# Chunk steps of a bidirectional Mamba layer: one stream's product on GpSimd, a state update in two operations, decays between the two halves of the scores

## The chip, the cores and the metric

The kernel runs on the 8 cores of one Trainium2 chip, each with eight of the 64 images; the cores exchange nothing in the part that is described here. Each core has a matrix engine (TensorE, PE in the profile, with its weight loads as PEld), VectorE (DVE), ScalarE (ACT), GpSimd (POOL) and SyncE (SP), which only issues transfers. The metric is the device time of the slowest core in microseconds (us). Before the change it is 689.55 us, the median of 3 runs (688.67 to 690.82).

## What is computed

The reference normalizes an image, adds a convolutional LSTM that runs over its columns, turns the result into 1024 tokens of 64 channels, adds a Mamba-like layer in both directions over the tokens, and then a mixture of experts. The change touches only the Mamba layer. Cut to its core:

```
def _ssd(xh, dt, A, Bm, Cm):                      # per direction and image
    xdt = xh * dt[..., None]
    dA = dt * A
    Acs = jnp.cumsum(dAc, axis=2)                 # within a chunk of tokens
    Lmat = jnp.exp(_segsum(dAc.transpose(0, 1, 3, 2)))
    Y_diag = jnp.einsum('bcln,bcsn,bchls,bcshp->bclhp', Cc, Bc, Lmat, xc)
    decay_st = jnp.exp(Acs[:, :, -1:, :] - Acs)
    states = jnp.einsum('bcln,bclh,bclhp->bchpn', Bc, decay_st, xc)
    chunk_decay = jnp.exp(Acs[:, :, -1])
    def step(carry, inp):
        st, dec = inp
        new = st + carry * dec[:, :, None, None]
        return (new, carry)
    _, prev = jax.lax.scan(step, init, (states, chunk_decay))
    Y_off = jnp.einsum('bcln,bchpn,bclh->bclhp', Cc, prev, jnp.exp(Acs))
    return (Y_diag + Y_off).reshape(b, l, h, p)
y  = _ssd(...) + xh * D[None, None, :, None]
yg = y * jax.nn.silu(z)
```

The kernel uses its own chunk of 128 tokens; the sum over chunks gives the same function.

## The kernel before

A core first runs the LSTM for all eight images (to about 200 us), and then works on four pairs of images. For each pair there is a front part (projections, causal convolutions, and the experts of the pair before), and then a **chunk stage**. In a chunk stage there are four streams q (two directions times two images) and eight chunks k (`NCH`); the bidirectional streams go over the chunks in opposite order, so `chunk(q, k)` is k or 7 - k. Stages 1 to 3 carry work of the next pair "behind" them: its layer norm and transposes are called by `begin(behind, quarter)` at fixed quarters of a step (a step has four). Stage 4 carries none.

Every engine has its own queue in a fixed order, written out by hand; semaphores such as `exp_done` or `m_done` count finished operations. For one chunk of all streams the work is:

- TensorE, `decays` (L677) and then the masks (L681): the segment sums of a chunk into four PSUM banks, 128x512 each. L677 may overwrite the banks only when the four exponentials of the chunk before have read them (`exp_done`).
- ScalarE, L984: four exponentials, PSUM to `LMS[k % 2]` in SBUF.
- TensorE, `scores` (L694): C times B of a chunk, in two halves e (two streams each) into one PSUM bank. The first half waits for the products of the chunk before (`m_done`).
- VectorE, `times_scores` (L1316): four products of the exponentials with the scores, in place in `LMS`.
- TensorE, `within` (L706): the product with x of the chunk; `states` (L726): the chunk's contribution to the state; `carried` (L715): the product with the state from before.
- VectorE: the skip connection (L1334) for two streams, then the state updates of these two (L1343; copies at k = 0, L1341), and the same for the other two. `ST` holds the state, and `ELAST` the decay of a whole chunk.
- GpSimd: `XDEC` (L1427, the decayed x of the next chunk) and the gate's product (L1443), which waits for the skips.

Chunk k's `within` waits for the products of chunk k; the scores of chunk k + 2 and the decays of chunk k + 3 are issued in the same step k. So TensorE runs, in step k: within(k), states(k), carried(k), scores(k + 2), decays(k + 3). On VectorE a step has the four products of chunk k + 1, with parts of the next pair's layer norm between them (L1100, L1106 in step 2), and then the skips and updates of chunk k. ScalarE's square of the layer norm (L816) stands ahead of the exponentials of chunk 4.

## Time and profile before

| | before |
|---|---|
| median of 3 runs | 689.55 us |
| profiled execution | 686.8 us |
| its span (slowest core, 3) | 685.0 us |
| spans of the 8 cores | 675.4 to 685.0 us |
| mean granted TensorE clock, core 3 | 0.886 |
| busy on core 3: PE | 543.7 us (79%) |
| PEld | 341.7 us (50%) |
| DVE | 443.2 us (65%) |
| ACT | 321.3 us (47%) |
| POOL | 211.1 us (31%) |

The profile is of one execution, on the slowest core; what stands in rows or in this table is from it. "PEclk" is the clock that TensorE was granted, as a share of full speed (2.4 GHz; the lower level is 1.2 GHz). In a timeline row the first number is the start, the second the time from the first start to the last end of the group, and the bracket is the idle time of the engine ahead of it and what ended it. Busy shares are means over parts of the program with different limits.

### The profile page before, as it was taken

To read this page: it belongs to the slowest core of one execution; us is meant where nothing else is said; L and a number is where in the kernel's file an instruction comes from. 1 tells how busy PE (TensorE), PEld (TensorE's weight loads), DVE (VectorE), ACT (ScalarE), POOL (GpSimd) and SP (SyncE) were. 2 spreads that over 40 slices of the span, in tenths; PEclk is the share of its full clock that TensorE was granted. 3 is DMA by queue.
4 is the path that set the end of the run, shared out by engine and by line. 5 is a ranking of instruction groups with operands and counts; after the bars stand their busy time and mean duration, and the time that the engine had idled before them with its cause. 6 is when DMAs were issued, how large, how long until landed. Compare 5 with 4: busy or idle time off the path is not lost.

```text
span 685.0 us, 19839 instructions; the slowest of 8 cores (675.4 to 685.0 us)
## 1 busy us (share of the span) xinstructions
PE 543.7 (79%) x8516; PEld 341.7 (50%) x8516; DVE 443.2 (65%) x958; ACT 321.3 (47%) x698; POOL 211.1 (31%) x317
## 2 busy tenths in 40 slices
PE   0079997746988899979888998999789879897257
PEld 0068886632455673435466533646653353674142
DVE  0757776542726784868768666876876687684544
ACT  0055553346473367763335685614569560444100
POOL 0124554300444341152324307214340711453100
PEclk9999999756985799989979999898999999799659
DMA  8200001010500100520110023200000420100021
GB/s 221 88 4 4 5 5 48 31 56 0 122 1 1 33 3 2 111 53 21 32 33 3 2 47 77 63 19 16 2 3 15 109 62 0 33 3 3 0 61 32
DMA packets 10024, 24.40 MB, mean 36 GB/s; under 512 B 2360, under 2 KB 5584, under 8 KB 8912
## 3 DMA queue, kind: packets, MB, share of 16 engines
q1 hardware_dynamic: 8400, 21.57, 12.9%
q10 hardware_dynamic: 1536, 1.55, 0.9%
q8 instruction: 67, 1.10, 0.7%
q14 instruction: 21, 0.17, 0.1%
HBM read 6.87 MB, written 3.67 MB: 15 GB/s over the span
## 4 chain that ended last, share of the span: by engine, by line
PE 58%; DVE 21%; ACT 10%; issue 5%; POOL 2%; ACTq 2%; DMA 1%; POOLq 0%; DVEq 0%
PE ps L427 12%; PE ps L514 7%; PE ps L694 6%; DVE sb_work L1316 5%; PE ps L706 4%; PE ps L617 4%; PE ps L536 4%; PE ps L509 3%; PE ps L601 3%; PE ps L715 2%; PE ps L681 2%; PE ps L459 2%; DVE sb_work L1106 2%; DVE sb_work L1194 2%; DVE sb_work L1100 1%
## 5 line engine op out<-in xcount | busy, mean ns | idle before, releaser
L984 ACT ACTIVATE sb_work<-ps 128x512 f32<-128x512 f32 x128 | 67.2, 600 | 73.7 <-PE ps L706 63.4
L427 PE MATMUL ps<-sb_work 64*64 64x36 f32 (+31 forms) x3024 | 89.8, 256 | 11.0 <-issue 10.3
L1316 DVE TENSOR_TENSOR sb_work<-sb_work,ps 128x512 f32<-128x512 f32 x128 | 80.1, 682 | 19.6 <-PE ps L694 18.4
L427 PEld LDWEIGHTS ps<-sb_work 64*64 64x64 f32 x3024 | 78.6, 146 | 16.6 <-issue 11.3
L1443 POOL TENSOR_TENSOR sb_work<-sb_work 128x256 f32<-128x256 f32 x64 | 45.8, 726 | 111.0 <-DVE sb_work L1334 110.9
L1392 POOL TENSOR_TENSOR sb_work<-sb_work,sb_hdelta 128x512 bf16<-128x512 f32 x32 | 37.3, 1201 | 111.6 <-DVE sb_work L1161 111.6
L694 PE MATMUL ps<-sb_work 32*128 32x128 f32 x256 | 52.6, 332 | 17.3 <-DVE sb_work L1316 15.5
L1427 POOL TENSOR_TENSOR sb_work<-sb_work 128x256 f32<-128x256 f32 x64 | 45.5, 733 | 46.4 <-DVE sb_work L1194 46.4
L514 PE MATMUL ps<-sb_work,sb_wc 128*128 128x512 f32 x128 | 57.3, 597 | 0.0
L694 PEld LDWEIGHTS ps<-sb_work 32*128 32x128 f32 x256 | 38.9, 215 | 31.2 <-DVE sb_work L1316 19.1
L1264 DVE TENSOR_TENSOR sb_work<-sb_work,ps 128x512 f32<-128x512 f32 x64 | 41.1, 684 | 19.4 <-PE ps L601 19.4
L1334 DVE SCALAR_TENSOR_TENSOR sb_work<-sb_work,sb_cols,ps 128x256 f32<-128x256 f32 x64 | 30.5, 477 | 28.5 <-PE ps L715 24.9
L1374 POOL TENSOR_TENSOR sb_work<-sb_work 128x128 f32<-128x128 f32 (+30 forms) x62 | 24.6, 397 | 75.1 <-ACT sb_work L811 46.6
L706 PE MATMUL ps<-sb_work 128*32 128x128 f32 x1024 | 43.2, 321 | 4.4 <-DVE sb_work L1334 4.4
L1088 DVE TENSOR_TENSOR ps<-ps,sb_work 64x128 f32<-64x128 f32 (+30 forms) x124 | 33.4, 269 | 18.8 <-ACT sb_work L811 14.9
L459 PE MATMUL ps<-sb_ident,sb_work 128*128 128x128 f32 x128 | 25.6, 349 | 24.1 <-DVE sb_work L1125 20.4
L858 ACT ACTIVATE sb_work<-ps,sb_cols 128x512 f32<-128x512 f32 x48 | 31.5, 685 | 19.0 <-PE ps L514 16.7
L514 PEld LDWEIGHTS ps<-sb_work,sb_wc 128*128 128x128 f32 x128 | 23.4, 189 | 31.6 <-issue 30.9
L706 PEld LDWEIGHTS ps<-sb_work 128*32 128x32 f32 x1024 | 32.1, 128 | 13.1 <-issue 6.4
L805 ACT ACTIVATE ps<-ps 128x128 f32<-128x128 f32 (+31 forms) x63 | 14.8, 236 | 48.5 <-PE ps L427 48.5
L427 PE MATMUL ps<-sb_ones_bf,sb_work 64*64 64x128 bf16 (+31 forms) x504 | 30.7, 218 | 8.1 <-ACT sb_work L798 6.3
L919 ACT ACTIVATE sb_work<-ps 128x512 f32<-128x512 f32 x8 | 4.8, 598 | 68.4 <-PE ps L617 68.4
(173 smaller groups left out, 1078.1 us busy)
## 6 DMA issues: line engine op xcount, KB each, us to landing
sb_work<-sb_work SPq DMA_DIRECT2D x48, 256.0 KB, 4.7
out<-sb_work SPq DMA_DIRECT2D x8, 256.0 KB, 3.2
sb_work<-t_scratch SPq DMA_DIRECT2D x3, 512.0 KB, 3.6
sb_work<-in_x SPq DMA_DIRECT2D x4, 256.0 KB, 7.5
sb_work<-in_x ACTq DMA_DIRECT2D x4, 256.0 KB, 6.6
t_scratch<-sb_work SPq DMA_DIRECT2D x1, 768.0 KB, 5.8
sb_reset<-in_reset SPq DMA_DIRECT2D x1, 512.0 KB, 7.4
sb_work<-in_share_of SPq DMA_DIRECT2D x1, 512.0 KB, 6.9
```

The lines of the kernel that those rows point to most:

```text
L427: ins = mm(to, w, rhs[rows], start=start, stop=stop, skip_group_check=True, tile_position=(C * h, C * (h ^ GATE_AT[g][3])))
L459: t = nc.tensor.transpose(dst[:, Q * (k % KH):Q * (k % KH + 1)], src[:, Q * k:Q * k + Q], ident[:])
L514: ins = mm(o, wc[:, e, jj, 0:DI], xs[:, a:a + HALF], start=jj == 0, stop=jj == 1)
L694: ins = mm(ps[:, 4, Q * q:Q * q + Q], BCS[p0:p0 + 32, b, Q * c:Q * c + Q], C4[p0:p0 + 32, q, Q * c:Q * c + Q], start=True, stop=True, tile ...
L706: ins = mm(ps[hs, bank, ys], XDT[:, q, c, hs], LMS[k % 2][:, q, h, :], start=q % 2 == 0, stop=k == 0, skip_group_check=True, tile_position ...
L984: do(LMS[k % 2][:, q, :, :], ps[:, q, :].rearrange("p (h t) -> p h t", h=HEADS), ACT.Exp, bias=0.0).then_inc(exp_done.sem, 1)
L1088: tt(ig[mine], gate(GATE_I, n, h, N), GG[par][other, 0:N], ALU.mult).then_inc(ig_done, 1)
L1264: tt(XW[i % NST], XD[:, b, HALF * u:HALF * u + HALF], ps[:, 4 + i % 2, :], ALU.mult).then_inc(scaled.sem, 1)
L1316: tt(LM[:, q, :, :], LM[:, q, :, :], ps[:, 4, Q * q:Q * q + Q].unsqueeze(1).to_broadcast([P, HEADS, Q]), ALU.mult).then_inc(m_done.sem, 1)
L1392: tt(V[:, k, :, :], W2[:, Q * k:Q * k + Q].unsqueeze(1).to_broadcast([P, HEADS, Q]), hdelta[:].unsqueeze(2).to_broadcast([P, HEADS, Q]), A ...
L1427: tt(hv(XDEC[:, k % 2, 2 * e:2 * e + 2, :]), hv(XDT[:, 2 * e:2 * e + 2, c, :]), ZT[:, c, 2 * e:2 * e + 2, HEADS:2 * HEADS].unsqueeze(3).to ...
L1443: tt(SZ[:, qs, cs], SZ[:, qs, cs], XC[:, qs, cs], ALU.mult).then_inc(yg_done.sem, 1)
```

## The change

There are three parts.

First, the product of the last stream (q = 3) goes from VectorE to GpSimd (L1457 of the new kernel). GpSimd reads its operands from SBUF, so ScalarE copies this stream's scores out of PSUM into one of two new tiles `GS` (L1001), right after the chunk's last exponential. The copy waits for the second half of the scores. VectorE's first product of a chunk waits for the copy (`gs_done`), and so do the next chunk's first scores; the fourth stream's `within` waits for GpSimd's product (`mp_done`).

Second, the four state updates become a multiplication of the whole `ST` with `ELAST` (L1363) and an addition of the new part from PSUM (L1365), after both skips; at k = 0 a memset takes the multiplication's place. `ELAST` of the backward streams is copied in reversed order, so that one index k serves all four streams.

Third, TensorE issues the first half of the scores, then the decays of the next chunk, then the second half, and then the masks. The transposes of the next pair that stood between scores and decays (quarter 4k + 2) now stand ahead of the scores.

```diff
@@ def decays / masks
                 for q in range(NST):
                     c, rows = chunk(q, k), stream(q)
                     mm(ps[:, q, :], U[rows, Q * c:Q * c + Q], V[rows, c, :, :], start=True, stop=False, skip_group_check=True,
                        tile_position=(rows.start, 0))
+
+            def masks(k):
+
                 for q in range(NST):
                     for m in range(0, Q, MB):
...
@@ def scores
                 elif k:
-                    await_(pe, m_done, t, NST * k)
+                    await_(pe, m_done, t, (NST - 1) * k)
+                    await_(pe, gs_done, t, k)
...
@@ def within
-                await_(pe, m_done, t, NST * k + q + 1)
+                if q < NST - 1:
+                    await_(pe, m_done, t, (NST - 1) * k + q + 1)
+                else:
+                    await_(pe, mp_done, t, k + 1)
...
@@ def chunks, TensorE
                     begin(behind, 4 * k + 1)
+                    begin(behind, 4 * k + 2)
                     if k + 2 < NCH:
-                        for e in range(2):
-                            scores(t, k + 2, e)
-                    begin(behind, 4 * k + 2)
-                    if k + 3 < NCH:
-                        decays(t, k + 3)
+                        scores(t, k + 2, 0)
+                        if k + 3 < NCH:
+                            decays(t, k + 3)
+                        scores(t, k + 2, 1)
+                        if k + 3 < NCH:
+                            masks(k + 3)
                     begin(behind, 4 * k + 3)
...
@@ def chunks, ScalarE
                             do(LMS[k % 2][:, q, :, :], ps[:, q, :].rearrange("p (h t) -> p h t", h=HEADS), ACT.Exp, bias=0.0).then_inc(exp_done.sem, 1)
+                            if q == NST - 1:
+                                await_(act, g_mm, t, k + 1)
+                                if k >= 2:
+                                    await_(act, mp_done, t, k - 1)
+                                do(GS[k % 2], ps[:, 4, Q * q:Q * q + Q], ACT.Copy).then_inc(gs_done.sem, 1)
...
@@ def times_scores, VectorE
                     LM = LMS[k % 2]
+                    if q == NST - 1:
+                        return
                     if q == 0:
+
+                        await_(dve, gs_done, t, k + 1)
                         await_(dve, g_mm, t, k + 1)
...
@@ def chunks, VectorE
-                        if k:
-                            await_(dve, st_done, t, NST * (k - 1) + 2 * e + 2)
-                        for q in (2 * e, 2 * e + 1):
-                            new = ps[:, 6 + e, 2 * Q + HD * (q % 2):2 * Q + HD * (q % 2) + HD]
-                            if k == 0:
-                                cp(ST[:, q, :], new).then_inc(st_done.sem, 1)
-                            else:
-                                stt(ST[:, q, :], ST[:, q, :], ELAST[:, q, c:c + 1], new, ALU.mult, ALU.add).then_inc(st_done.sem, 1)
+                    new = ps[:, 6:8, 2 * Q:2 * Q + 2 * HD].rearrange("p e (b m) -> p e b m", b=2)
+                    state = ST.rearrange("p (e b) m -> p e b m", e=2)
+                    if k == 0:
+                        nc.vector.memset(ST, 0.0).then_inc(st_done.sem, 1)
+                    else:
+                        await_(dve, st_done, t, 2 * k)
+                        tt(ST, ST, ELAST[:, :, k:k + 1].to_broadcast([P, NST, HD]), ALU.mult).then_inc(st_done.sem, 1)
+                    await_(dve, st_done, t, 2 * k + 1)
+                    tt(state, state, new, ALU.add).then_inc(st_done.sem, 1)
...
@@ def chunks, GpSimd
+                def times_scores(k):
+
+                    LM = LMS[k % 2][:, NST - 1, :, :]
+                    await_(pool, exp_done, t, NST * (k + 1))
+                    await_(pool, gs_done, t, k + 1)
+                    tt(LM, LM, GS[k % 2].unsqueeze(1).to_broadcast([P, HEADS, Q]), ALU.mult).then_inc(mp_done.sem, 1)
+
                 decayed_x(0)
+                times_scores(0)
                 for k in range(NCH):
                     if k + 1 < NCH:
                         decayed_x(k + 1)
+                        times_scores(k + 1)
```

The first place is TensorE's queue at the start of a chunk stage, up to the middle of step 0. L677, L681, L694, L706 and L726 are decays, masks, scores, within and states, and L459 is a transpose of the next pair. Before:

```order
L677 MATMUL ps<-sb_work 128x512 x4
L681 MATMUL ps<-sb_mask,sb_ident_bf 64x4x64 x8
L694 MATMUL ps<-sb_work 128x128 x4
L677 MATMUL ps<-sb_work 128x512 x4
L681 MATMUL ps<-sb_mask,sb_ident_bf 64x4x64 x8
L694 MATMUL ps<-sb_work 128x128 x4
L677 MATMUL ps<-sb_work 128x512 x4
L681 MATMUL ps<-sb_mask,sb_ident_bf 64x4x64 x8
L706 MATMUL ps<-sb_work 32x128 x16
L726 MATMUL ps<-sb_work 32x32 x16
L694 MATMUL ps<-sb_work 128x128 x4
L459 MATMUL ps<-sb_ident,sb_work 128x128 x4
```

In the new kernel the same operations are L680, L687, L701, L716, L736 and L463:

```order
L680 MATMUL ps<-sb_work 128x512 x4
L687 MATMUL ps<-sb_mask,sb_ident_bf 64x4x64 x8
L701 MATMUL ps<-sb_work 128x128 x2
L680 MATMUL ps<-sb_work 128x512 x4
L701 MATMUL ps<-sb_work 128x128 x2
L687 MATMUL ps<-sb_mask,sb_ident_bf 64x4x64 x8
L701 MATMUL ps<-sb_work 128x128 x2
L680 MATMUL ps<-sb_work 128x512 x4
L701 MATMUL ps<-sb_work 128x128 x2
L687 MATMUL ps<-sb_mask,sb_ident_bf 64x4x64 x8
L716 MATMUL ps<-sb_work 32x128 x16
L736 MATMUL ps<-sb_work 32x32 x16
```

Each group of scores is now two, with the next chunk's decays between them, and the transpose that followed the scores of step 0 has moved ahead of them.

The second place is VectorE's queue in steps 0 and 1: products (L1316), skips (L1334) and state updates (L1343). Before, from the updates of step 1:

```order
L1316 TENSOR_TENSOR sb_work<-sb_work,ps 128x512 x4
L1334 SCALAR_TENSOR_TENSOR sb_work<-sb_work,sb_cols,ps 128x2x128
L1343 SCALAR_TENSOR_TENSOR sb_work<-sb_work,ps 128x32 x2
L1334 SCALAR_TENSOR_TENSOR sb_work<-sb_work,sb_cols,ps 128x2x128
L1343 SCALAR_TENSOR_TENSOR sb_work<-sb_work,ps 128x32 x2
```

The same step in the new kernel, where the products are L1337 and the skips L1355:

```order
L1337 TENSOR_TENSOR sb_work<-sb_work,ps 128x512 x3
L1355 SCALAR_TENSOR_TENSOR sb_work<-sb_work,sb_cols,ps 128x2x128 x2
L1363 TENSOR_TENSOR sb_work<-sb_work 128x128
L1365 TENSOR_TENSOR sb_work<-sb_work,ps 128x128
```

There are three products in place of four, and both skips stand ahead of the two state operations.

The third place is GpSimd's queue at a stage's start, where L1449 is the decayed x (L1427 before), L1457 the new product and L1474 the gate's product (L1443 before); L1468 is a copy of 128x1024 that was L1437.

```order
L1449 TENSOR_TENSOR sb_work<-sb_work 128x256 x2
L1457 TENSOR_TENSOR sb_work<-sb_work 128x512
L1449 TENSOR_TENSOR sb_work<-sb_work 128x256 x2
L1457 TENSOR_TENSOR sb_work<-sb_work 128x512
...
L1474 TENSOR_TENSOR sb_work<-sb_work 128x2x128 x2
```

The new product stands behind the decayed x of its chunk, and ahead of the gate's product of the chunk before it.

## Rows read from the trace of the kernel before

**Rows 1.** Windows, core 3: start:end, length, busy (x instructions), PEclk, DMA share, GB/s.
```profile
207.86:261.56 53.70, 47.34 (x912) 35.37 (x912) 38.37 (x85) 25.90 (x47) 22.11 (x31) 0.78 0.04 12
334.43:386.35 51.92, 45.20 (x912) 34.72 (x913) 38.28 (x85) 26.19 (x48) 22.12 (x31) 0.84 0.08 23
459.35:508.88 49.53, 42.18 (x912) 32.06 (x912) 38.19 (x85) 26.20 (x48) 22.11 (x31) 0.90 0.05 13
581.40:625.97 44.57, 39.42 (x896) 30.31 (x896) 34.11 (x82) 19.03 (x36) 23.09 (x33) 0.89 0.06 14
341.68:348.98 7.30, 7.24 (x91) 5.31 (x89) 5.56 (x14) 2.06 (x4) 2.55 (x4) 0.50 0.01 2
468.18:473.76 5.58, 5.52 (x90) 4.41 (x88) 3.80 (x11) 2.06 (x4) 2.55 (x4) 0.71 0.01 3
```

**Rows 2.** Timeline of PE, stage 4: a full-speed step, the last step and the stage's end.
```profile
598.95 1.14 PE L694 MATMUL ps<-sb_work 32*128 32x128 f32 x5
599.73 0.39 PE L677 MATMUL ps<-sb_work 32*128 32x512 bf16 x2
599.93 0.27 PE L694 MATMUL ps<-sb_work 32*128 32x128 f32 x1
...
600.57 0.63 PE L681 MATMUL ps<-sb_mask,sb_ident_bf 128*64 128x256 bf16 x8
...
603.43 0.37 PE L694 MATMUL ps<-sb_work 32*128 32x128 f32 x1
...
622.41 1.08 PE L706 MATMUL ps<-sb_work 128*32 128x128 f32 x32 [1.73 <-DVE sb_work L1334]
...
625.97 0.65 PE L536 MATMUL ps<-sb_work,sb_ones_di 128*64 128x512 f32 x2 [1.19 <-DVE sb_work L1343]
```

**Rows 3.** Timelines of PE, ACT and DVE at the start of stage 2.
```profile
335.31 1.47 PE L694 MATMUL ps<-sb_work 32*128 32x128 f32 x8
337.21 0.39 PE L677 MATMUL ps<-sb_work 32*128 32x512 bf16 x4 [0.43 <-ACT sb_work L984]
...
339.50 1.14 PE L694 MATMUL ps<-sb_work 32*128 32x128 f32 x5 [1.34 <-DVE sb_work L1316]
...
335.09 2.07 ACT L984 ACTIVATE sb_work<-ps 128x512 f32<-128x512 f32 x4 [0.28 <-PE ps L681]
...
336.98 2.47 DVE L1316 TENSOR_TENSOR sb_work<-sb_work,ps 128x512 f32<-128x512 f32 x4
```

**Rows 4.** Timelines of PE and ACT in step 2 of stage 2.
```profile
360.00 1.47 PE L694 MATMUL ps<-sb_work 32*128 32x128 f32 x8 [2.29 <-DVE sb_work L1316]
361.84 0.40 PE L677 MATMUL ps<-sb_work 32*128 32x512 bf16 x4 [0.37 <-ACT sb_work L984]
...
359.75 2.04 ACT L984 ACTIVATE sb_work<-ps 128x512 f32<-128x512 f32 x4
```

**Rows 5.** Timelines of PE and ACT in step 4 of stage 2.
```profile
371.66 1.47 PE L694 MATMUL ps<-sb_work 32*128 32x128 f32 x8 [0.62 <-DVE sb_work L1316]
372.87 0.48 PE L677 MATMUL ps<-sb_work 32*128 32x512 bf16 x4
...
371.74 1.07 ACT L984 ACTIVATE sb_work<-ps 128x512 f32<-128x512 f32 x2
```

**Rows 6.** Groups by form (busy, mean ns | idle ahead, releaser); L1427 min/median/max ns.
```profile
L1316 DVE TENSOR_TENSOR sb_work<-sb_work,ps 128x512 f32<-128x512 f32 x128 | 80.1, 682 | 19.6 <-PE ps L694 18.4
L1443 POOL TENSOR_TENSOR sb_work<-sb_work 128x256 f32<-128x256 f32 x64 | 45.8, 726 | 111.0 <-DVE sb_work L1334 110.9
L805 ACT ACTIVATE ps<-ps 128x128 f32<-128x128 f32 x32 | 8.4, 262 | 22.7 <-PE ps L427 22.7
L1247 DVE TENSOR_TENSOR sb_work<-sb_work 128x128 f32<-128x128 f32 x4 | 1.2, 291 | 0.1
L1343 DVE SCALAR_TENSOR_TENSOR sb_work<-sb_work,ps 128x32 f32<-128x32 f32 x112 | 22.4, 242 | 0.0
...
L1427 POOL TENSOR_TENSOR sb_work<-sb_work x64: 608/617/1592, 207.9 to 619.1; 128x256 f32<-128x256 f32 x64
```

More of the change, by code:

```diff
@@ L740, in chunks @@
                 decays(t, 0)
[L741 to L746 removed]
+                masks(0)
+                for k in range(2):
+                    scores(t, k, 0)
+                    decays(t, k + 1)
+                    scores(t, k, 1)
+                    masks(k + 1)
                 for k in range(NCH):
```

18 lines of the change are left out of this document (7 added, 11 removed).

## The prediction

> **What bounds the kernel now.** I read the windows by stage first [rows 1]. The four chunk stages on the slowest core take 53.70 us (the first; the recurrence stands ahead of it), 51.92, 49.53 and 44.57 us. In all four TensorE (PE) has the largest busy time, and the change touches nothing outside these stages except one copy order, so the whole forecast is made inside them. The second reading is TensorE's own timeline of a full-speed step in the fourth stage [rows 2]: scores start at 598.95 and the next step's scores at 603.43, so a step is 4.48 us, no row between them has an idle time in brackets, and scores and decays together take from 598.95 to the masks at 600.57, that is 1.62 us. There TensorE itself is the bound, and work taken from VectorE is worth nothing. The third reading is the places where TensorE waits [rows 3 to 5]: the stage's start, step 2, step 4, and the last step, where there is no other TensorE work to cover VectorE's tail. All terms below belong to one of these places.
>
> **The change, part by part.**
>
> *VectorE and GpSimd.* VectorE loses one of four products of a step, 0.68 us by its group [rows 6], 0.62 us as spaced in the trace (2.47 us for four, [rows 3]). GpSimd gets it. Its price has no row: a GpSimd product of 128x256 takes 0.73 us at L1443 and 0.62 us (median) at L1427 [rows 6], so 128x512 is between 1.2 and 1.5 us, and up to 2.0 us if it is lengthened as the slowest L1427 (1.59 us for half the size) was; I take 1.25, since its second operand comes from SBUF as in L1427. GpSimd's step is then two L1443, two L1427 and this: 1.45 + 1.23 + 1.25 = 3.9 us of 4.48, so it hides, with 0.5 us to spare. ScalarE adds one copy of 128x128 from PSUM; the nearest row is L805, PSUM to PSUM, 0.26 us [rows 6]. That copy is on a path: VectorE's first product of a chunk now waits for it, and the copy for the second half of the scores.
>
> *The order on TensorE.* Before, both halves of the scores stood ahead of the decays. Now the second half stands behind the decays, and the decays of a step wait for the four exponentials of the step before them. Where those are long done, the decays only fill the pause between the halves. Scores alone are 1.47 us in [rows 4], scores with decays 1.62 us, so the fill can save between 0 and 0.15 us; I take 0.15. Where the exponentials are late, the second half waits with the decays, and behind it the masks, the exponentials, the copy and VectorE's products. Half of a score group is 0.55 to 0.75 us (1.47 / 2, less the overlap of its two halves) and up to 1.1 us where the granted clock is at the lower level. Place by place:
> - Start of a stage [rows 3]. The four exponentials start at 335.09 and end at 337.16; decays run at 337.21. Before, the scores had been done since 336.78, and VectorE started its four products at 336.98 and ended at 339.45, which released the next scores at 339.50. Now the second half comes after the decays: 337.21 + 0.33 + 0.6 = 338.15, the copy ends at about 338.45, three products of 0.62 follow to 340.35, and the next scores start at about 340.4: +0.9, less one fill of 0.15, **+0.75** (0.35 to 1.1; the low end is a copy that starts at once after a short half).
> - Steps 1 and 3, exponentials ready: 2 x -0.15 = **-0.3** per stage; in the fourth stage, which carries no other work, steps 1 to 3: **-0.45**.
> - Step 2 of stages 1 to 3 [rows 4]. The scores wait 2.29 us for VectorE's products, and the decays then another 0.37 us for exponentials that start at 359.75 and last 2.04 us. The exponentials follow the layer norm of the next pair, not the products, so a shorter wait in front of the scores gives nothing, while the second half moves behind 361.84: **+0.55**, up to 1.05 at the lower clock.
> - Step 4 of all stages [rows 5]. The scores wait 0.62 us at 371.66 and the decays start at 372.87, right after the exponentials' end (371.74 + 1.07 = 372.81). Again the decays don't move and the second half comes after them: **+0.55** (0.35 to 0.85).
> - Steps 5 and 6, and a stage's end: see the state update.
>
> *The state update.* Four operations of 0.24 us by the group, 0.20 as spaced, two behind each skip [rows 6], become two of 128x128 after both skips. The first reads two SBUF operands, and the nearest row is L1247 with 0.29 us; the second reads PSUM, some 0.26. That is 0.55 for 0.8: -0.25 if nothing else happens. But the first skip releases GpSimd's gate product, 0.73 us, and the multiplication can fall inside it. L1427 in SBUF, 0.62 us, was stretched to 1.59 us [rows 6], so these engines do lengthen each other. If the multiplication waits for the end of the product in flight, it costs up to +0.55 over its duration. The tail is exposed only where TensorE has nothing else, in the last step (the wait of 1.73 us at 622.41, [rows 2]) and at the fourth stage's end: **+0.2** each, between -0.25 and +0.55.
>
> The Trainium skill, "SBUF — State Buffer", section "Who interferes with whom", says that the shared port pair is an exclusive lock held for a whole instruction, and that a VectorE instruction with two SBUF inputs competes with a GpSimd one that reads SBUF. The stretched L1427 agrees. By that rule each exposed tail costs about +0.35, and without it -0.25.
>
> *Clock.* Stage 2 holds a step of 7.30 us at a granted clock of 0.50, the lower of the two levels (1.2 GHz), and stage 3 the same step in 5.58 us at 0.71 [rows 1]: 1.7 us for a step that falls wholly to the lower level. What precedes it is a stage start with TensorE waiting, and the change lengthens these waits. I take **+1.0** in all, between -1.7 and +6.8 (one such step less, or one more in each stage).
>
> *Sum.* Stages 1 to 3: 0.75 - 0.3 + 0.55 + 0.55 + 0.2 = 1.75 each, 5.25 together. Stage 4: 0.75 - 0.45 + 0.55 + 0.2 + 0.2 = 1.25. With the clock's 1.0: +7.5 us. The profiled execution took 686.8 us, so that it would take 694.3. The median of the runs, 689.55, lies 2.75 higher; the same shift gives 697.05, about **697.0 us**. The low ends of all terms without the clock give +2.1 (691.7), the high ends +12.7 (702.2).
>
> **Rivals.**
> - *The waits shrink (faster).* VectorE has 0.62 us less ahead of the scores at steps 2 and 4 [rows 4, 5]. If the exponentials were ready a little earlier than these rows say, for instance since masks of the step before start sooner, both waits would shrink and the second half would cost nothing. Stages 1 to 3: 0.75 - 0.3 - 0.6 - 0.6 + 0 = -0.75; stage 4 about -0.3; with one slow step less at a stage start (-1): -3.5, **686.0 us**. It decides if the exponentials end more than 0.3 us before the first half of the scores does. Against it: at both places the decays start within 0.06 us of the exponentials' end.
> - *The second half doesn't wait (same).* If TensorE could run the second half while the decays wait, steps 2 and 4 cost nothing and the start only the copy: 0.3 - 0.3 + 0.2 = 0.2 per stage, about +0.8, **690.4 us**. For it: a decay starts at 599.73, ahead of score records at 599.93 that the program puts in front [rows 2]. Against it: none of those waits for a signal, and no row shows a matmul that passes one which waits. The Trainium skill, "TensorE: Matmul & The Clock Gate", section "The mechanism", says that matmuls start and end in program order; these two rows differ from that for starts. By the rule steps 2 and 4 cost 0.55 each, by a free order nothing.
> - *GpSimd becomes the bound (slower still).* At 2.0 us for its product its step is 4.65 us, which with the hand-overs is some 0.15 us over TensorE's: 28 steps add about 4 us, **701 us**. It decides from a product of 1.8 us on.
>
> **How the numbers follow.** A run of this kernel can be told from no change beyond about 0.3%, or 2.1 us: faster is under 687.5, slower over 691.6. The forecast has 0.60 (its own range 692 to 702), the shrinking waits 0.12, the free second half 0.16, GpSimd 0.12. Of the shrinking waits 0.10 falls under 687.5, the rest between; of the free half 0.14 lies between and 0.02 above. So faster is 0.10, same 0.16, slower 0.74. The range leaves out the shrinking waits and the far end of the clock: 689 to 703.
>
> **What would show it.** Right: at a stage's start VectorE's first product begins over 1 us after the exponentials' end; at steps 2 and 4 the scores stand in two pieces with the decays between, the first piece's wait shorter, and TensorE idle in front of the decays; full-speed steps still near 4.4 us; GpSimd's product near 1.25 us; a tail of 1.6 us or more in the last step. Wrong: score halves in one piece in front of waiting decays, full-speed steps over 4.6 us with a wait for GpSimd, or stages 1 to 3 no longer than before.

## The result and the profile after

The change makes the kernel faster: the ratio to the runs of before is **0.995** (95% interval 0.9932 to 0.9968), which on a before of 690.87 us is 687.4 us. Six of its twelve runs were disturbed and are left out of that ratio; the other six lie between 686.21 and 687.73 us. A second set of runs (e13 below) gave 0.9953 (0.9934 to 0.9971). The forecast was 697.0 us, slower, so its sign was wrong. This section shows what the trace has, and it is not a faster chunk stage.

The four chunk stages on core 3 of the changed kernel, as windows (start:end, length, busy time of PE, PEld, DVE, ACT and POOL, then PEclk, DMA share, GB/s); they answer to [rows 1].

```profile
203.47:258.24 54.77, 45.98 (x913) 35.92 (x914) 34.26 (x63) 27.91 (x55) 32.35 (x39) 0.78 0.04 12
330.77:384.65 53.88, 44.65 (x913) 35.12 (x913) 34.26 (x63) 28.25 (x56) 32.38 (x39) 0.81 0.08 22
457.14:510.95 53.81, 44.57 (x912) 35.08 (x912) 34.27 (x63) 28.26 (x56) 32.36 (x39) 0.81 0.05 12
583.44:626.31 42.87, 36.23 (x897) 29.24 (x897) 30.92 (x58) 21.46 (x44) 33.46 (x41) 0.92 0.07 15
```

Stages 1 to 3 are 1.1, 2.0 and 4.3 us longer than on core 3 before, at a lower or equal clock; only the fourth is shorter (44.57 before, at a clock of 0.89). VectorE's busy time fell by 4 us a stage, GpSimd's rose by 10. Added over the stages and averaged over the eight cores, the stages take 202.2 us in this trace and 198.1 us in the trace of before. A fair pair is stage 2 on core 7, before and after, as both rows have a granted clock of 0.90 and their low stretches (the times at the lower clock) are the same two, 6.8 and 3.4 us:

```profile
334.44:383.96 49.52, 42.18 (x912) 32.06 (x912) 38.17 (x85) 26.19 (x48) 22.11 (x31) 0.90 0.09 24
```

```profile
328.52:379.43 50.91, 41.01 (x913) 32.32 (x913) 34.82 (x63) 28.26 (x56) 32.30 (x39) 0.90 0.08 23
```

The stage is 1.4 us longer at an equal clock, where the forecast had 1.75.

The places of the prediction, in order. First PE in a full-speed step of the fourth stage, then the last step and the stage's end; these answer to [rows 2].

```profile
603.56 0.59 PE L701 MATMUL ps<-sb_work 32*128 32x128 f32 x3
603.92 0.39 PE L680 MATMUL ps<-sb_work 32*128 32x512 bf16 x3
...
604.32 0.71 PE L701 MATMUL ps<-sb_work 32*128 32x128 f32 x4
...
607.83 0.59 PE L701 MATMUL ps<-sb_work 32*128 32x128 f32 x3
...
622.50 1.08 PE L716 MATMUL ps<-sb_work 128*32 128x128 f32 x32 [1.54 <-DVE sb_work L1355]
...
626.31 1.08 PE L540 MATMUL ps<-sb_work,sb_ones_di 128*64 128x512 f32 x4 [1.44 <-DVE sb_work L1365]
```

The step is 4.27 us (603.56 to 607.83) where it was 4.48: the decays fill the pause between the halves. The exposed tail of the last step is 0.19 us shorter than before (1.54 for 1.73; the forecast named 1.6 or more), the one at the end 0.25 us longer (1.44 for 1.19).

The start of stage 2 on PE, ACT and DVE, answering to [rows 3].

```profile
331.65 0.71 PE L701 MATMUL ps<-sb_work 32*128 32x128 f32 x4
333.55 0.40 PE L680 MATMUL ps<-sb_work 32*128 32x512 bf16 x4 [1.20 <-ACT sb_work L996]
333.79 0.60 PE L701 MATMUL ps<-sb_work 32*128 32x128 f32 x4
...
336.67 0.79 PE L701 MATMUL ps<-sb_work 32*128 32x128 f32 x2 [1.73 <-DVE sb_work L1337]
...
331.43 2.06 ACT L996 ACTIVATE sb_work<-ps 128x512 f32<-128x512 f32 x4 [0.28 <-PE ps L687]
334.43 0.28 ACT L1001 ACTIVATE sb_work<-ps 128x128 f32<-128x128 f32 x1 [0.93 <-PE ps L701]
...
334.74 1.88 DVE L1337 TENSOR_TENSOR sb_work<-sb_work,ps 128x512 f32<-128x512 f32 x3 [1.34 <-ACT sb_work L1001]
```

The exponentials end at 333.49, the second half of the scores at 334.39, the copy follows, and VectorE starts 1.25 us after the exponentials' end. From the first chunk's exponentials (331.43) to the next scores (336.67) it takes 5.24 us; before it was 4.41 us (335.09 to 339.50).

Steps 2 and 4 of stage 2 on PE and ACT, answering to [rows 4, 5].

```profile
354.07 0.71 PE L701 MATMUL ps<-sb_work 32*128 32x128 f32 x4 [1.70 <-DVE sb_work L1337]
356.51 0.61 PE L680 MATMUL ps<-sb_work 32*128 32x512 bf16 x4 [1.73 <-ACT sb_work L996]
356.92 1.05 PE L701 MATMUL ps<-sb_work 32*128 32x128 f32 x4
...
367.83 0.71 PE L701 MATMUL ps<-sb_work 32*128 32x128 f32 x4 [0.54 <-DVE sb_work L1337]
369.63 0.61 PE L680 MATMUL ps<-sb_work 32*128 32x512 bf16 x4 [1.10 <-ACT sb_work L996]
370.04 1.06 PE L701 MATMUL ps<-sb_work 32*128 32x128 f32 x4
...
354.41 2.04 ACT L996 ACTIVATE sb_work<-ps 128x512 f32<-128x512 f32 x4
...
368.50 1.07 ACT L996 ACTIVATE sb_work<-ps 128x512 f32<-128x512 f32 x2
```

One wait has become two. At step 2 TensorE waits 1.70 us for VectorE (2.29 before) and then 1.73 us for the exponentials (0.37 before). At step 4 it waits 0.54 and 1.10 us, where 0.62 us was all. From 356.0 and from 369.6 us on the granted clock of this core is at its lower level, and the second half takes 1.05 us. The waits are longer, not shorter: nothing in these places explains a faster kernel.

The costs of the new operations on core 3, by line (min/median/max ns), answering to [rows 6].

```profile
L1457 POOL TENSOR_TENSOR sb_work<-sb_work x32: 1267/1281/1287, 208.2 to 619.9; 128x512 f32<-128x512 f32 x32
...
L1001 ACT ACTIVATE sb_work<-ps x32: 277/278/278, 207.8 to 618.5; 128x128 f32<-128x128 f32 x32
...
L1363 DVE TENSOR_TENSOR sb_work<-sb_work x28: 282/600/654, 221.2 to 625.3; 128x128 f32<-128x128 f32 x28
```

GpSimd's product takes 1.28 us (1.25 was assumed) and the copy 0.28. The multiplication with `ELAST` takes 0.28 us where no GpSimd gate product is in flight when it starts, or one that ends within 0.15 us, and 0.60 us in the median, where a gate product is under way.

### The profile page after: what moved, and what is told of

Same layout as the page of the kernel before. It is cut to its first block and busy times, and to the rows that moved or that the text cites. A ratio compares the mean times of both kernels' runs of the same rounds, so it can differ in the third digit from the quotient of the medians.

```text
span 685.3 us, 19891 instructions; the slowest of 8 cores (680.8 to 685.3 us)
## 1 busy us (share of the span) xinstructions
PE 538.6 (79%) x8516; PEld 344.7 (50%) x8516; DVE 427.8 (62%) x862; ACT 329.4 (48%) x730; POOL 251.8 (37%) x349
## 5 line engine op out<-in xcount | busy, mean ns | idle before, releaser
L431 PE MATMUL ps<-sb_work 64*64 64x36 f32 (+30 forms) x3024 | 90.5, 258 | 8.9 <-issue 8.1
L1337 DVE TENSOR_TENSOR sb_work<-sb_work,ps 128x512 f32<-128x512 f32 x96 | 61.0, 682 | 45.9 <-ACT sb_work L1001 45.9
L1474 POOL TENSOR_TENSOR sb_work<-sb_work 128x256 f32<-128x256 f32 x64 | 46.5, 743 | 55.2 <-DVE sb_work L1355 54.6
L1449 POOL TENSOR_TENSOR sb_work<-sb_work 128x256 f32<-128x256 f32 x64 | 45.6, 731 | 44.3 <-DVE sb_work L1211 44.3
L701 PE MATMUL ps<-sb_work 32*128 32x128 f32 x256 | 50.9, 325 | 13.4 <-DVE sb_work L1337 13.2
L701 PEld LDWEIGHTS ps<-sb_work 32*128 32x128 f32 x256 | 40.7, 217 | 25.6 <-DVE sb_work L1337 16.1
L1281 DVE TENSOR_TENSOR sb_work<-sb_work,ps 128x512 f32<-128x512 f32 x64 | 41.1, 683 | 19.0 <-PE ps L605 19.0
L1457 POOL TENSOR_TENSOR sb_work<-sb_work 128x512 f32<-128x512 f32 x32 | 40.9, 1280 | 20.3 <-ACT sb_work L1001 20.2
L716 PE MATMUL ps<-sb_work 128*32 128x128 f32 x1024 | 43.1, 321 | 3.6 <-issue 2.0
L1355 DVE SCALAR_TENSOR_TENSOR sb_work<-sb_work,sb_cols,ps 128x256 f32<-128x256 f32 x64 | 28.9, 477 | 23.6 <-PE ps L725 20.0
L463 PE MATMUL ps<-sb_ident,sb_work 128*128 128x128 f32 x128 | 24.9, 341 | 23.7 <-DVE sb_work L1142 18.8
L716 PEld LDWEIGHTS ps<-sb_work 128*32 128x32 f32 x1024 | 31.8, 127 | 12.5 <-issue 9.4
L1428 POOL TENSOR_TENSOR sb_work<-sb_work 128x1024 f32<-128x1024 f32 x8 | 18.7, 2356 | 51.2 <-DVE sb_work L1207 51.2
```

The source lines that it names most:

```text
L431: ins = mm(to, w, rhs[rows], start=start, stop=stop, skip_group_check=True, tile_position=(C * h, C * (h ^ GATE_AT[g][3])))
L701: ins = mm(ps[:, 4, Q * q:Q * q + Q], BCS[p0:p0 + 32, b, Q * c:Q * c + Q], C4[p0:p0 + 32, q, Q * c:Q * c + Q], start=True, stop=True, tile ...
L716: ins = mm(ps[hs, bank, ys], XDT[:, q, c, hs], LMS[k % 2][:, q, h, :], start=q % 2 == 0, stop=k == 0, skip_group_check=True, tile_position ...
L1281: tt(XW[i % NST], XD[:, b, HALF * u:HALF * u + HALF], ps[:, 4 + i % 2, :], ALU.mult).then_inc(scaled.sem, 1)
L1337: tt(LM[:, q, :, :], LM[:, q, :, :], ps[:, 4, Q * q:Q * q + Q].unsqueeze(1).to_broadcast([P, HEADS, Q]), ALU.mult).then_inc(m_done.sem, 1)
L1449: tt(hv(XDEC[:, k % 2, 2 * e:2 * e + 2, :]), hv(XDT[:, 2 * e:2 * e + 2, c, :]), ZT[:, c, 2 * e:2 * e + 2, HEADS:2 * HEADS].unsqueeze(3).to ...
```

## The experiments

Theory A: the terms of the prediction hold, and the gain lies outside the stages. Theory B: the new order itself makes the gain. Theory C, formed after the first runs: the metric is the slowest of eight cores, and what decides is how long each core runs at the lower clock in its stages. The values of the table, the ratio aside, are means over the runs, beside runs of before on the same chip (see the last column for the batch). "Mean" is the mean over the cores' spans less that of before, "slowest" the same for the slowest core, in us; "spread" is slowest less fastest core. The spread of before was 13.3 to 13.9 us in all four batches. The clock stands at 0.50 or 1.00 in every kept trace, so the time that a core ran at the lower level can be worked out for every run, as 2 x (1 - granted clock) x span; "low" is that time less that of before, in us, for the mean and for the slowest core. Before it is 153 to 157 us on the mean core and 167 to 169 us on the slowest. The 95% interval of an entry is up to 1.2 us either way for the mean, 1.6 for the slowest, 4 for low on the mean core and 8 for low on the slowest.

| run | order: start | order: steps | product | state | ratio (95%) | mean | slowest | spread | low, mean | low, slowest | batch |
|---|---|---|---|---|---|---|---|---|---|---|---|
| e1 | new | new | - | - | 0.9957 (0.9939 to 0.9974) | +2.1 | -2.0 | 5.6 | -3.2 | -13.2 | 1 |
| e2 | - | - | new | - | 1.0047 (1.0026 to 1.0069) | +6.2 | +3.5 | 8.5 | +18.0 | +12.1 | 1 |
| e3 | - | - | - | new | 1.0016 (0.9994 to 1.0038) | +3.6 | +1.1 | 9.0 | +5.9 | -1.6 | 1 |
| e4 | - | - | new | new | 1.0001 (0.998 to 1.0022) | +2.3 | +0.5 | 10.1 | +4.7 | +7.6 | 1 |
| e6 | new | - | - | - | 0.9957 (0.9934 to 0.998) | +0.6 | -2.4 | 8.9 | -5.1 | -8.0 | 2 |
| e7 | - | new | - | - | 0.9912 (0.9881 to 0.9943) | -2.8 | -5.5 | 7.7 | -15.0 | -18.7 | 2 |
| e8 | new | new | new | - | 0.9969 (0.9941 to 0.9997) | +2.1 | -2.7 | 4.2 | -2.8 | -14.2 | 2 |
| e9 | - | new | new | new | 0.993 (0.9905 to 0.9956) | -4.0 | -5.2 | 10.4 | -14.8 | -11.4 | 3 |
| e10 | - | new | new | - | 0.99 (0.9859 to 0.9941) | -5.7 | -7.2 | 9.9 | -18.1 | -13.4 | 3 |
| e11 | before, matmuls added | | | | 0.9968 (0.9943 to 0.9993) | -0.9 | -2.4 | 10.7 | -6.8 | -10.6 | 3 |
| e12 | e7, matmuls added | | | | 0.9918 (0.9893 to 0.9942) | -2.7 | -5.6 | 7.2 | -16.4 | -18.1 | 3 |
| e13 | new | new | new | new | 0.9953 (0.9934 to 0.9971) | +0.9 | -3.3 | 5.2 | -5.3 | -12.6 | 4 |
| e14 | - | new, not 2, 4 | - | - | 0.9861 (0.9828 to 0.9894) | -6.3 | -9.9 | 5.6 | -15.2 | -22.1 | 4 |
| e15 | - | only 2, 4 | - | - | 1.0044 (1.0026 to 1.0062) | +6.9 | +2.7 | 5.3 | +5.2 | +0.5 | 4 |
| e16 | - | new, not 2, 4 | new | - | 0.9887 (0.986 to 0.9914) | -5.0 | -8.2 | 6.2 | -10.6 | -15.8 | 4 |

Over the 15 rows the two go together: the slowest core's time follows its low-clock time with about 0.35 us for each us, the mean core's with about 0.37 us (straight lines through the rows, so an estimate and no proof of what causes what).

**The three parts alone.** e1 keeps only the new order, e2 only the product, e3 only the state update, and e4 undoes the order:

```diff
 e1: the changed kernel, with the product and the state update undone
-                    if q == NST - 1:
-                        return
...
-                        tt(ST, ST, ELAST[:, :, k:k + 1].to_broadcast([P, NST, HD]), ALU.mult).then_inc(st_done.sem, 1)
+                                stt(ST[:, q, :], ST[:, q, :], ELAST[:, q, c:c + 1], new, ALU.mult, ALU.add).then_inc(st_done.sem, 1)
```

> The new TensorE order alone (decays between the halves of the scores); VectorE keeps all four products and the four state updates. Theory A (the step terms of the prediction hold, and the slowest core of before was slowed by something outside the chunk stages): the four stages of a core sum to about 4 to 6 us more than the 198 us mean of before, stages 1 to 3 about 1.3 us longer each, and the ratio is 1.003 to 1.008. Theory B (the order itself is the gain): the ratio is 0.995 or less.

```diff
 e2: the changed kernel, with the state update and the order undone
-                        scores(t, k + 2, 0)
-                        if k + 3 < NCH:
-                            decays(t, k + 3)
-                        scores(t, k + 2, 1)
+                        for e in range(2):
+                            scores(t, k + 2, e)
```

> GpSimd's product and ScalarE's copy alone; TensorE's order and the state updates are those of before. Theory A: stage sums within 2 us of before, ratio 0.997 to 1.001, since VectorE's shorter group only helps where TensorE waits for it. Theory B': the one product fewer on VectorE is the whole gain: stage sums 3 us shorter or more, ratio 0.995 or less.

```diff
 e3: the changed kernel, with the product (the first piece of e1) and the order (e2) undone
-                    if q == NST - 1:
-                        return
...
-                        scores(t, k + 2, 0)
-                        if k + 3 < NCH:
-                            decays(t, k + 3)
-                        scores(t, k + 2, 1)
```

> The state update in two operations alone. Theory A: only the last step and the stage's end see it, 0.2 us in each of four stages, ratio 1.000 to 1.002. Rival: two operations are shorter than four, and the ratio is 0.999.

```diff
 e4: the changed kernel, with the order alone undone, at the start and in the steps
-                    scores(t, k, 0)
-                    decays(t, k + 1)
-                    scores(t, k, 1)
+                    for e in range(2):
+                        scores(t, k, e)
```

> The whole change with TensorE's order undone (both halves of the scores, then decays, then masks). Theory A: stage sums 4 to 6 us shorter than with the whole change, ratio 0.990 to 0.995 against before. Theory B: without the order the gain is gone, ratio 0.999 to 1.002.

The gain is the order's: 0.9957 alone, nothing without it (1.0001). By these ratios theory A is out; theory B's 0.995 is missed by a little in e1, and e4 lies in its range. The product alone is slower: 1.0047, outside both ranges of e2, and the stages add up to 207.1 us in its trace, where neither theory had more than about 200. The state update moves no ratio that can be told (1.0016, expected 1.000 to 1.002), though its mean core is 3.6 us later. Of theory A one thing did come: in e1's trace the stages add up to 200.8 us, 2.7 more than before (A had 4 to 6). And the two columns of the cores say more about the order: the mean core became 2.1 us *slower*, as the forecast's sign has it, and only the slowest core became faster, since the spread shrank from 13.9 to 5.6 us. That led to theory C.

**A second trace of before, and the order in two parts.** e5 is the kernel before, built again; e6 has the new order at a stage's start only, e7 in the steps only, e8 is the changed kernel with the old state updates:

```diff
 e6: e1, with the steps as before; e7: e1, with the start as before
-                        scores(t, k + 2, 0)
-                        if k + 3 < NCH:
-                            decays(t, k + 3)
-                        scores(t, k + 2, 1)
+                        for e in range(2):
+                            scores(t, k + 2, e)
...
-                    scores(t, k, 0)
-                    decays(t, k + 1)
-                    scores(t, k, 1)
+                    for e in range(2):
+                        scores(t, k, e)
```

```diff
 e8: the changed kernel with the state update of before
-                        tt(ST, ST, ELAST[:, :, k:k + 1].to_broadcast([P, NST, HD]), ALU.mult).then_inc(st_done.sem, 1)
+                                stt(ST[:, q, :], ST[:, q, :], ELAST[:, q, c:c + 1], new, ALU.mult, ALU.add).then_inc(st_done.sem, 1)
```

> The kernel before, in every operation and order, built again for a second trace. Theory C (the gain is the clock: the slowest core is the one whose low-clock stretches in the chunk stages are long): among its eight cores some stage 2, 3 or 4 has a first low stretch of 10 us or more, such a stage is 2 us or more longer than the same stage on a core with a stretch of 6.8 us, and the cores' spans differ by 8 us or more. Theory A (the slowest core is late for something ahead of the stages): the stages agree within 1 us between the cores, and the differences stand before the first stage.

> Of the new TensorE order only the two places at a stage's start; the steps, products and updates as before. Theory C1 (a different stage start shortens the first low stretch): stages 2 to 4 have no first low stretch over 6.8 us, ratio 0.997 or less. Theory C2 (the order in the steps does it): first low stretches of 10 to 14 us remain, ratio 0.999 to 1.004.

> Of the new TensorE order only the steps; the stage's start, products and updates as before. Theory C2: first low stretches of 6.8 us in stages 2 to 4 of all cores, spans within 6 us of each other, ratio 0.993 to 0.997 (the start's cost of 0.75 us a stage is saved against the order alone). Theory C1: long first stretches remain, ratio 0.999 to 1.004.

> New TensorE order and GpSimd's product, with the four state updates of before. If the order brings the steady clock and GpSimd's product shortens the waits behind it: ratio 0.993 to 0.996, at or under the order alone at 0.9957. The state update in two operations costs at an exposed tail (prediction: 0.2 us at the last step and at the fourth stage's end): this kernel is 0.5 to 1 us faster than the whole change. Rival: GpSimd's product brings the long low stretches that it showed alone, and the ratio is 1.000 or more.

The second trace of before shows the spread. Two of its cores (span, mean granted clock):

```profile
core 1: 687.3 us, clock 0.880
...
core 7: 672.1 us, clock 0.897
```

Core 1's stage 2 has a first low stretch of twice the length. Windows of 6.8 us from 5.8 us into that stage, columns as above:

```profile
334.46:341.28 6.82, 6.72 (x87) 5.15 (x88) 3.74 (x10) 2.07 (x4) 1.43 (x3) 0.50 0.01 2
341.28:348.11 6.83, 6.83 (x111) 5.07 (x114) 2.78 (x5) 2.56 (x5) 1.13 (x2) 0.50 0.01 4
```

The same place of stage 2 on core 0 of the changed kernel:

```profile
334.67:341.50 6.83, 6.43 (x88) 5.22 (x88) 3.03 (x6) 2.80 (x6) 3.50 (x5) 0.50 0.01 2
341.50:348.32 6.82, 6.67 (x139) 5.15 (x138) 4.42 (x11) 3.11 (x7) 5.65 (x9) 1.00 0.01 2
```

Before, TensorE goes on at half speed and gets through 111 matmuls; after, it gets through 139. Yet the whole stage takes 53.3 us here and 53.0 us on core 0 of the changed kernel, as that one has more low stretches later in the stage (6.8 us from 26.0 us on and 3.4 us from 39.7 us on; before's core 1 has twice 3.4 us). In the granted clock of all traces, the first low stretch of stages 2 to 4 lasts 6.8 us in 96 of 96 stages of the four traces with the new order at the start *and* in the steps (the changed kernel twice, e1, e8). With the old order in all steps (before twice, e2, e3, e4, e6, e11) it is 6.8 us in 77 of 168, and 10.2 us or more in the rest. So the first stretch is regular where both places have the new order. With the new order in the steps alone it isn't (18 of 24 in e7, 17 in e14, 7 in e9), though these three have an earlier mean core than the changed kernel. Nor is it the whole low time: in stages 2 and 3 this adds up to 10.2 to 20.5 us from core to core in the first trace of the changed kernel, as in the second of before. The spread of before isn't made in the stages alone either. In its first trace they take 195.9 to 199.7 us, but the first stage begins between 200.1 and 207.9 us, latest on the slowest core, as theory A has it; in the second trace they take 195.9 to 206.2 us, and the first stage begins between 199.4 and 202.7 us. What is left of theory C is the low-clock time of the whole run.

As to the expectations: e5 showed stretches of 13.7 us and a spread of 15 us, as theory C had it, and its stages differ between cores by more than A's 1 us. e6 kept long stretches (11 of 24 stages) and still gained 0.9957, so neither C1 nor C2 holds for it. e7 went beyond both ranges (0.9912, expected from 0.993); its stretches are 6.8 us in 18 of 24 stages, not in all. e8, at 0.9969 just above its range, was not faster than the whole change within the intervals, where 0.5 to 1 us was expected.

**The order in the steps with the other parts, and added work.** e9 is the changed kernel without the new start, e10 the same with the old state updates. e11 and e12 add matmuls that nobody reads, to before and to e7; the eight in step 2 stand behind a wait of their own, for a layer-norm result of the next pair (`res_done`):

```diff
 e9: the changed kernel with the start as before; e10: also the state update of before
-                    scores(t, k, 0)
-                    decays(t, k + 1)
-                    scores(t, k, 1)
+                    for e in range(2):
+                        scores(t, k, e)
```

```diff
 e11: before; e12: e7, each with these lines added
+            def extra(n):
+                rows = stream(0)
+                for i in range(n):
+                    mm(ps[:, 5, :], U[rows, 0:Q], V[rows, 0, :, :], start=True, stop=True, skip_group_check=True,
+                       tile_position=(rows.start, 0))
...
+                    if k == 0:
+                        extra(5)
...
+                    if k == 2:
+                        if behind is not None:
+                            await_(pe, res_done, behind, 2)
+                            extra(8)
```

> The whole change with TensorE's order undone at the two places of a stage's start alone. The order at the start costs a core about 0.6 us in each stage, as the fourth stage shows at equal low-clock time (43.26 us with it, 42.62 us without), so 2 to 3 us in all: ratio against before 0.988 to 0.992. Rival: what the start costs in waiting it gives back in an earlier return of the clock, and the ratio stays at 0.994 to 0.996.

> The new TensorE order in the steps with GpSimd's product, without the order at the start and with the old state updates. If GpSimd's product shortens the waits of steps 2 and 4 as its one product fewer on VectorE suggests: at or under the order in the steps alone, ratio 0.988 to 0.991. Rival: the copy on ScalarE in front of VectorE's first product takes that back, or the product alone brings long low stretches as in its own run: 0.994 to 1.000.

> The kernel before with matmuls added whose result nobody reads (32x512 bf16 into a bank that is free then): 5 at a stage's start while TensorE waits for VectorE's products, and 8 in step 2 of stages 1 to 3 in the same kind of wait. It only adds work. Theory C (low-clock stretches decide): the first low stretch of stages 2 and 3 is 6.8 us on more cores, the cores' spans lie closer, ratio 0.990 to 0.996. Rival (what matters is the order of the useful work): the additions delay scores where the clock is low, ratio 1.000 to 1.006.

> The order in the steps with the same added matmuls. Theory C: at least as fast as the order in the steps alone, ratio 0.985 to 0.991, with low time in the stages under the 52 us that it had in its trace. Rival: nothing is left to gain, or the additions delay useful work: 0.992 to 1.000.

Without the start the whole change gains more on the mean (-4.0 against +0.9 us with it), though its ratio of 0.993 is just above the range that was expected, and the intervals of the two ratios overlap. e10, at 0.990, is within its range. The added matmuls leave theory C undecided. On before the ratio is 0.9968, between the two ranges: the low-clock time fell by 6.8 us on the mean core, but in the trace the first stretch was 6.8 us in only 9 of 24 stages, less often than before. On e7 they gave nothing (0.9918 beside 0.9912), and the stages of that trace hold 58.9 us of low time, not under the 52 that was expected.

**Which steps.** The prediction put a gain on the steps whose exponentials are ready and a loss on steps 2 and 4. e14 and e15 take one each, e16 adds the product to e14, and e13 is the changed kernel again:

```diff
 e14: e7 with this condition; e15: with k in (2, 4); e16: e14 with the product
+                    split = k not in (2, 4)
+                    if split:
+                        begin(behind, 4 * k + 2)
                     if k + 2 < NCH:
                         scores(t, k + 2, 0)
-                        if k + 3 < NCH:
+                        if split and k + 3 < NCH:
                             decays(t, k + 3)
                         scores(t, k + 2, 1)
...
+                        if not split:
+                            decays(t, k + 3)
```

> The whole change again, beside runs of the kernel before on the same chip, for the mean over the cores as well as the slowest. If the gain is one of spread (theory C): the cores' mean within 2 us of before's, on either side, and the slowest core 3 to 5 us earlier, ratio 0.993 to 0.997. Rival: every core gains alike, mean and slowest 3 to 5 us lower.

> The order of the steps only where the exponentials are ready (all steps but 2 and 4); products and updates as before. If the order acts through the first low stretch, which lies in steps 0 and 1: as good as the order in all steps, ratio 0.987 to 0.991, and 0.5 to 1 us less per stage at equal low time, since the late halves of steps 2 and 4 are spared. Rival: the order in steps 2 and 4 is what shortens the stretches, ratio 0.997 to 1.002.

> The order of the steps only in steps 2 and 4, where the prediction put +0.55 us each. If the order acts through the first low stretch in steps 0 and 1: no gain, long first stretches remain, and stages are some 1 us longer at equal low time, ratio 1.001 to 1.006. Rival as above: ratio 0.991 to 0.996.

> The order only in the ready steps with GpSimd's product and the old state updates: the version that the runs so far point to. If the terms add up, at or under the order in the steps with the product (0.990): 0.985 to 0.990. Rival: without the order in steps 2 and 4 the product brings back the long low stretches, 0.994 to 1.003.

e14 and e15 came out on the sides that the prediction's local terms say. The ready steps alone give **0.9861**, a little beyond the expected range and the best kernel of the study; steps 2 and 4 alone give 1.0044. The rival is out: the late halves cost. At equal clock steps 2 and 4 together cost 0.2 us in the fourth stage (below), less than the 0.5 to 1 us that was expected. The changed kernel (e13) did all that was expected of a gain by spread: a mean core 0.9 us slower and a slowest core 3.3 us faster, with a spread of 5.2 us for 13.5 us. e16 is within its range and not better than e14: with the product the low-clock time of the mean core fell by 10.6 us, without it by 15.2.

**Terms at equal clock.** In the fourth stage no other work runs, and one row each can be found with a granted clock of 0.92 (one low stretch of 6.8 us). Windows of before (core 0), the changed kernel (core 0), e1 (core 0), e6 (core 2), e7, e8 and e14 (core 0), columns as above:

```profile
573.73:616.38 42.65, 37.50 (x897) 29.10 (x897) 34.11 (x82) 19.03 (x36) 23.14 (x33) 0.92 0.06 15
```

```profile
581.74:624.98 43.24, 36.60 (x897) 29.51 (x897) 30.93 (x58) 21.46 (x44) 33.52 (x41) 0.92 0.07 15
```

```profile
580.33:623.59 43.26, 36.48 (x896) 29.42 (x897) 34.10 (x82) 19.02 (x36) 23.10 (x33) 0.92 0.06 15
```

```profile
578.56:621.76 43.20, 36.72 (x897) 28.99 (x897) 34.19 (x82) 19.03 (x36) 23.11 (x33) 0.92 0.06 15
```

```profile
575.50:618.12 42.62, 37.17 (x896) 29.41 (x896) 34.01 (x82) 19.02 (x36) 23.10 (x33) 0.92 0.06 15
```

```profile
580.31:623.07 42.76, 36.56 (x897) 29.47 (x897) 29.41 (x74) 21.21 (x44) 33.07 (x41) 0.92 0.07 15
```

```profile
576.56:618.96 42.40, 37.42 (x896) 29.47 (x896) 34.05 (x82) 19.01 (x36) 23.10 (x33) 0.92 0.06 15
```

Read against 42.65: the new start costs 0.55 us (e6), the ready steps give 0.25 (e14), steps 2 and 4 take back 0.22 (e7 less e14), start and steps together cost 0.61 (e1). The product gives 0.50 (e8 less e1), the state update costs 0.48 (changed kernel less e8). The whole is +0.59 by these rows. Where in the stage the low stretch falls moves a row by up to 0.4 us: on core 3 of the changed kernel it starts 0.9 us earlier in the stage than on core 0, and the row is 42.87 at the same 0.92 (the first section). So the whole is +0.2 to +0.6, and a difference of 0.2 between kernels is told only where the stretch falls alike, as for the product, the state update and e7 less e14.

The steps themselves, from one `within` to the next in the same traces, are free of this from step 1 on. Steps 1 to 3 take 4.49 us before and 4.27 with the new order. Step 4 takes 4.49 and 4.93. From the stage's start to the first `within` it is 8.92 us before, 9.61 with the new start (e6, e1), and 9.33 with start and product (e8). The product also takes 0.29 us off step 6 (4.11 to 3.82), which is the wait of 1.73 us of [rows 2]. The state update costs 0.15 us in step 5, 0.10 in step 6 and 0.25 at the end; these are the last two waits without it (e8, core 3), for the 1.54 and 1.44 us with it:

```profile
620.33 1.08 PE L716 MATMUL ps<-sb_work 128*32 128x128 f32 x32 [1.44 <-DVE sb_work L1355]
...
623.89 1.08 PE L540 MATMUL ps<-sb_work,sb_ones_di 128*64 128x512 f32 x4 [1.19 <-DVE sb_work L1364]
```

## Why the prediction was wrong

- **The bound and the places: right.** The waits of the trace stand where the prediction put them, and the signs of the order's terms hold in isolated runs (e14 faster, e15 slower). At an equal clock a stage with other work is 1.4 us longer (core 7) for 1.75 forecast, and the fourth 0.2 to 0.6 us for 1.25. So the local sum of +6.5 us is too large, but of the right sign.
- **Start of a stage, +0.75:** 0.83 us in the trace (5.24 for 4.41), and in the fourth stage 0.40 to the first `within` (9.32 us in the changed kernel, 8.92 before), the product's share included. VectorE's first product begins 1.25 us after the exponentials' end, over the 1 us that was named.
- **Ready steps, -0.15 each:** 0.22 us each in the fourth stage, over the 0 to 0.15 that was named. As a price at equal clock that is near. What the order does to the clock was not seen: e14 is 6.3 us earlier on the mean core, far more than even 0.22 us for each of the 12 steps that it changes (2.6 us).
- **Steps 2 and 4, +0.55 each:** step 4 costs 0.44 us in the fourth stage, at full speed. At the lower clock the second half alone takes 1.05 us (the row at 356.92), the upper bound. e15 is 6.9 us later on the mean core, more than seven late steps at 0.55 (3.9 us); its low-clock time rose by 5.2 us.
- **GpSimd's product, hidden, 0:** it takes 1.28 us and hides, but with it the wait in front of the last step is 0.29 us shorter (e8 beside e1), which the forecast, that counted the product fewer at the start alone, left out. With the old order the product alone has 18 us more low-clock time and a mean core 6.2 us later (e2), which no term held.
- **State update, +0.4 in the fourth stage:** 0.48 us at equal clock, 0.35 of it at the two tails that were named and 0.15 in step 5. The Trainium skill, "SBUF — State Buffer", section "Who interferes with whom", calls the ports that VectorE and GpSimd share an exclusive lock; the multiplication's 0.28 us alone and 0.60 us in the median agree with it.
- **Clock, +1.0: this step failed.** It was sized as if longer waits in front of a step bring more low-clock time. Over the runs of e13 the low-clock time fell instead, from 155.6 to 150.3 us on the mean core and from 168.8 to 156.2 us on the slowest. At about 0.37 and 0.35 us for each us (the lines through the table) that is an estimated 2.0 and 4.4 us back, where the forecast had 1.0 us lost. The order in the steps alone lowers it most (-15.0 us on the mean core in e7, -15.2 in e14); with the new start as well it is -3.2 (e1). Where in the run it fell, the traces don't tell: the stages hold 58.9 and 61.0 us of low time in the two traces of before, and 61.9 and 58.0 us in the two of the changed kernel.
- **The base failed too.** The sum was made against one execution and carried to the median by a constant of 2.75 us. But the metric is the slowest of eight cores, and before's cores differ by 13.5 us. Their mean over 20 runs beside e13 was 683.2 us and the slowest 689.9 us; for the changed kernel 684.1 and 686.6. So the mean core moved by +0.9 us, in the direction of the forecast but an eighth of its size, and the slowest by -3.3 us: the distance from the mean to the slowest core, which the sum took as fixed, shrank from 6.7 to 2.5 us. The two traces of before have mean cores of 679.3 and 677.9 us, under its runs; a sum on top of such a trace starts too low.
- **The range.** Added again, the low and high ends that are named, without the clock and with the fill at 0.15, give +1.9 and +12.4 us, not +2.1 and +12.7. The measured time lies below all of these.
- **The rivals.** "The waits shrink" was near the measured time (686.0) by luck: the trace shows the waits split and longer in sum. Only its one slow step less points the right way. "The second half doesn't wait" is out: it starts at 356.92, behind the decays that waited. The Trainium skill, "TensorE: Matmul & The Clock Gate", section "The mechanism", has matmuls start in order, and behind a wait this trace agrees. GpSimd didn't become the bound.

Left open: why the order of the ready steps lowers the low-clock time, and the late steps, the product alone and the state update alone raise it. It is not told by TensorE's busy time, as the two pairs of windows show. The part of the change that makes it faster is shown by taking parts out; the way from the order to the clock is not.

## What to carry to other kernels

Where the metric is the slowest of several cores, look at the spread of the cores over several runs before adding up microseconds on one trace: an edit can slow the mean core and still win. Put a piece of work that waits for another engine between two others only where what it waits for is ready: here the same move, made alone in the steps where it mostly isn't, cost 0.4%, and made alone in the others it gave 1.4%, most of which is clock and not the 0.22 us of a step. Undo parts one by one after a gain as well: without the new start and without the order in steps 2 and 4 the mean core was clearly earlier; for the state update the ratios don't tell, only the 0.48 us of the fourth stage.

## What the runs showed of the hardware

TensorE's clock stayed at its lower level in a stretch in which its busy time was 6.83 of 6.83 us, and was at full speed in one with 6.67 of 6.82 us. The Trainium skill, "TensorE: Matmul & The Clock Gate", section "What's actually happening", lets the clock follow how busy the engine has been; the busy time of the profile doesn't show that difference here. The same instructions took 50.2 us in stage 2 of before's second trace on cores with 13.7 us at the lower clock in it, 51.9 with 17.1 us and 53.3 with 20.5 us. Over the runs of before the slowest core had 12 to 14 us more low-clock time than the mean core, in a program in which all cores do the same. A VectorE multiplication of 128x128 with two SBUF operands took 0.28 us alone and up to 0.65 us beside a GpSimd product.
